# SiLU by tanh on ScalarE and a product on GpSimd, tile by tile, in a fused graph and state-space kernel

### What is the reference?

```python
x = x + relu(a_norm @ layernorm(x) @ W.T + b)
h = layernorm(x) @ W_fc1.T + b_fc1
u, z = split(h @ W_in.T)
u = silu(conv4(u) + conv_b)              # SiLU of u
dt, B, C = split(u @ W_xproj.T)
delta = softplus(dt @ W_dt.T + b_dt)
s = exp(delta * A) * s + delta * u * B   # per row, a scan
y = (sum over states of s * C) + u * D
y = y * silu(z)                          # SiLU of z
x = x + (y @ W_out.T) @ W_fc2.T + b_fc2
```

### What was edited?

SiLU(x) is computed as (x/2)(1 + tanh(x/2)). ScalarE takes each tile of u and z from PSUM: a tanh of half the argument into a tile th, half the argument itself into the destination, and 1 added to th; GpSimd multiplies the two in place, SILU_LAG = 4 units later. There is one th, so a tanh waits for the product of the tile before. The biases are halved once in the setup. Tables are loaded by hand around the two runs of softplus terms in a chunk (log before, tanh after). In the first chunk's prologue SiLU goes tile by tile too. The delta products of GpSimd stay 12 units behind; the columns of C keep two chunks in place of eight, and many slots move.

```diff
-Z_HIGH_AT = [96, 101, 109, 118]
-SKIP_AT = [[78, 95, 106, 114], [14, 21, 32, 42]]
-DBC_AT = [85, 86, 87, 88, 89, 90, 92, 93]
-C_AT = 99
-DT_LOW_AT = [103, 107, 111, 115]
-GNN_AT = [0, 1, 2, 3, 4, 5, 6, 7, 8, 11, 12, 19, 24, 27, ...
+Z_HIGH_AT = [94, 108, 112, 114]
+SKIP_AT = [[78, 86, 110, 117], [14, 21, 32, 42]]
+DBC_AT = [87, 88, 89, 90, 91, 91, 92, 93]
+C_AT = 98
+DT_LOW_AT = [100, 102, 104, 106]
+GNN_AT = [0, 1, 2, 4, 4, 6, 7, 11, 11, 19, 19, 26, 28, 29, ...
-UD_AT = [[78, 90, 104, 115], [14, 23, 32, 42]]
-SILU_U_AT = [46, 66, 79, 93]
-SILU_Z_AT = [40, 60, 117, 3]
+UD_AT = [[78, 86, 95, 119], [14, 23, 32, 42]]
+DU_AT = [[x + 12 for x in DT_LOW_AT], [x + 12 for x in DT_HIGH_AT]]
+SILU_AT = sorted([(x + 1 + ACT_LAG, 0, "z", i) for i, x in enumerate(Z_LOW_AT + Z_HIGH_AT)] +
+                 [(x + ACT_LAG, 1, "u", i) for i, x in enumerate(CONV_AT)])
+SILU_LAG = 4
...
+            def silu(dst, use):
+
+                pool.wait_ge(tanh_ready, use)
+                nc.gpsimd.tensor_tensor(dst, dst, th[:], ALU.mult).then_inc(silu_done, 1)
...
+            def halves(dst, bias, use, first=False):
+
                 src = take()
-                nc.scalar.activation(u[:, i, :], src[:], ACT.Identity, bias=convb[:, i:i + 1]).then_inc(a_free, 1)
+                if not first:
+                    act.wait_ge(silu_done, use - 1)
+                nc.scalar.activation(th[:], src[:], ACT.Tanh, bias=bias, scale=0.5).then_inc(act_self, 1)
+                v = me.next()
+                nc.scalar.activation(dst, src[:], ACT.Identity, bias=bias, scale=0.5).then_inc(a_free, 1)
+                act.wait_ge(act_self, v)
+                nc.scalar.activation(th[:], th[:], ACT.Copy, bias=1.0).then_inc(tanh_ready, 1)
...
-            def silu_of_z(half):
-                for q in (2 * half, 2 * half + 1):
-                    nc.scalar.activation(zs[:, q, :], zs[:, q, :], ACT.Silu).then_inc(silu_z, 1)
-
-            def silu_of_u(tiles):
-                for i in tiles:
-                    nc.scalar.activation(u[:, i, :], u[:, i, :], ACT.Silu).then_inc(silu_u, 1)
...
                 if y in DT_LOW_AT:
                     if y == DT_LOW_AT[0]:
+                        log_tables()
                         act.wait_ge(drive_ready, k * UNITS + NS * G + DRIVE_FREE)
                     softplus_terms(DT_LOW_AT.index(y))
+                    if y == DT_LOW_AT[-1]:
+                        tanh_tables()
```

More of the change, by code:

```diff
@@ L76 @@
 ACT_LAG = 8
-POOL_LAG = 12
 Y_AT = [[65, 68, 71, 74], [0, 3, 6, 9]]
@@ L85 @@
 Z_LOW_AT = [22, 30, 40, 50]
-Z_HIGH_AT = [96, 101, 109, 118]
-SKIP_AT = [[78, 95, 106, 114], [14, 21, 32, 42]]
-DBC_AT = [85, 86, 87, 88, 89, 90, 92, 93]
-C_AT = 99
-DT_LOW_AT = [103, 107, 111, 115]
-GNN_AT = [0, 1, 2, 3, 4, 5, 6, 7, 8, 11, 12, 19, 24, 27, 28, 29, 32, 33, 34, 37, 38, 39, 42, 43, 44, 47, 48, 49, 52, 55, 56, 57,
-          63, 64, 65, 66, 69, 70, 71, 72, 73, 74, 75, 76, 81, 82, 83, 89, 90, 91, 92, 93, 94, 97, 98, 99, 100, 102, 103, 104, 105,
-          107, 108, 110]
+Z_HIGH_AT = [94, 108, 112, 114]
[3 more added lines that the diff above has]
+DT_LOW_AT = [100, 102, 104, 106]
+GNN_AT = [0, 1, 2, 4, 4, 6, 7, 11, 11, 19, 19, 26, 28, 29, 29, 32, 33, 34, 34, 38, 38, 39, 41, 43, 43, 44, 46, 48, 49, 49, 51, 52,
+          59, 60, 61, 62, 64, 64, 66, 66, 69, 69, 71, 72, 73, 73, 75, 75, 76, 81, 82, 83, 83, 88, 97, 97, 99, 99, 101, 102, 103, 105,
+          105, 107]
 assert len(GNN_AT) == NV and GNN_AT[NJ] > GNN_AT[NJ - 1] + 5
-UD_AT = [[78, 90, 104, 115], [14, 23, 32, 42]]
-SILU_U_AT = [46, 66, 79, 93]
-SILU_Z_AT = [40, 60, 117, 3]
+UD_AT = [[78, 86, 95, 119], [14, 23, 32, 42]]
+DU_AT = [[x + 12 for x in DT_LOW_AT], [x + 12 for x in DT_HIGH_AT]]
 X1_AT = [100, 101, 102, 103, 122, 123, 124, 125]
@@ L103, with silu_use @@
 XO_AT = 60
+SILU_AT = sorted([(x + 1 + ACT_LAG, 0, "z", i) for i, x in enumerate(Z_LOW_AT + Z_HIGH_AT)] +
+                 [(x + ACT_LAG, 1, "u", i) for i, x in enumerate(CONV_AT)])
+SILU_LAG = 4
+def silu_use(k, name, i, last=False):
+    order = [e[2:] for e in SILU_AT if not (last and e[2] == "u")]
+    return CT + k * 2 * CT + order.index((name, i)) + 1
 STORE_OUT_AT = 31
@@ L216, in build @@
         dbc = sb("dbc", T)
-        ccol = sb("ccol", NCH * TB, NS)
+        ccol = sb("ccol", 2 * TB, NS)
+        th = sb("th", T)
         bcast = sb("bcast", B_SLOTS, T)
@@ L286, in build @@
         ud_ready = sem("ud_ready")
-        silu_u = sem("silu_u")
-        silu_z = sem("silu_z")
+        tanh_ready = sem("tanh_ready")
+        silu_done = sem("silu_done")
         c_ready = sem("c_ready")
@@ L486, in chunk @@
                             drive_of(k, g, s, q)
[L487 to L490, removed]
+                            for at, _, name, i in SILU_AT:
+                                if x == at + SILU_LAG and not (last and name == "u"):
+                                    silu(u[:, i, :] if name == "u" else zs[:, i % G, :], silu_use(k, name, i, last))
+                            if x in DU_AT[1]:
+                                delta_du(k, G + DU_AT[1].index(x))
+                            if x in DU_AT[0] and not last:
+                                delta_du(k + 1, DU_AT[0].index(x))
                             if x == XO_AT and not last:
@@ L495, in _ @@
             start_out(0)
+            for i in range(CT):
+                silu(u[:, i, :], i + 1)
             for i in range(G):
@@ L521, in _ @@
             nc.scalar.activation(amat[:], amat[:], ACT.Exp).then_inc(act_const, 1)
+            nc.scalar.activation(convb[:], convb[:], ACT.Copy, scale=0.5)
             src = take()
-            nc.scalar.activation(bin_c[:], src[:, 0:2 * CT], ACT.Copy).then_inc(a_free, 1)
+            nc.scalar.activation(bin_c[:, 0:CT], src[:, 0:CT], ACT.Copy)
+            nc.scalar.activation(bin_c[:, CT:2 * CT], src[:, CT:2 * CT], ACT.Copy, scale=0.5).then_inc(a_free, 1)
             for i in range(CT):
@@ L550, in _ @@
             act.wait_ge(dve_const, 4 + 4 * CT)
-            me = Tally(2 * CT)
+            me = Tally(4 * CT)
             def gnn_out_first():
@@ L577, in in_out, with conv_out @@
                 act.dma_start(pre_dram[i * P:(i + 1) * P, bass.ds(k * T + TAPS - 1, T)], upre[:]).then_inc(pre_stored, 16)
-            def conv_out(i):
+            def halves(dst, bias, use, first=False):
                 src = take()
-                nc.scalar.activation(u[:, i, :], src[:], ACT.Identity, bias=convb[:, i:i + 1]).then_inc(a_free, 1)
+                if not first:
[5 more added lines that the diff above has]
+                nc.scalar.activation(th[:], th[:], ACT.Copy, bias=1.0).then_inc(tanh_ready, 1)
+            def conv_out(i, use, first=False):
+                halves(u[:, i, :], convb[:, i:i + 1], use, first)
             def dbc_out(k):
@@ L591, in c_out @@
                 src = take()
-                nc.scalar.activation(ccol[:, bass.ds(k * TB, TB), :],
+                nc.scalar.activation(ccol[:, bass.ds((k % 2) * TB, TB), :],
                                      src[:].rearrange("p (b e) -> p b e", b=TB)[:, :, R + NS:R + 2 * NS],
@@ L607, in softplus_terms, with log_tables, tanh_tables, z_out @@
                 nc.scalar.activation(du[:, i, :], du[:, i, :], ACT.Ln, bias=1.0).then_inc(soft_ready, 1)
[L609 to L613, removed]
+            def log_tables():
                 nc.scalar.preload_act_table_set("natural_log_exp_and_others")
-            def silu_of_z(half):
-                for q in (2 * half, 2 * half + 1):
-                    nc.scalar.activation(zs[:, q, :], zs[:, q, :], ACT.Silu).then_inc(silu_z, 1)
-            def silu_of_u(tiles):
-                for i in tiles:
-                    nc.scalar.activation(u[:, i, :], u[:, i, :], ACT.Silu).then_inc(silu_u, 1)
+            def tanh_tables():
+                nc.scalar.preload_act_table_set("exp_and_others")
+            def z_out(c, use):
+                halves(zs[:, c % G, :], bin_c[:, CT + c:CT + c + 1], use)
             def skip_term(g, q):
@@ L654, in beside @@
                     if y == DT_HIGH_AT[0]:
+                        log_tables()
                         act.wait_ge(drive_ready, k * UNITS + DRIVE_FREE)
                     softplus_terms(G + DT_HIGH_AT.index(y))
+                    if y == DT_HIGH_AT[-1]:
+                        tanh_tables()
                 if y - 1 in Z_LOW_AT:
@@ L659, in beside @@
                         act.wait_ge(d_full, d_use(k, 1, D_GROUP - 1, first, last) + 1)
-                    z_out(Z_LOW_AT.index(y - 1))
+                    z_out(Z_LOW_AT.index(y - 1), silu_use(k, "z", Z_LOW_AT.index(y - 1), last))
                 if y - 1 in Z_HIGH_AT:
@@ L663, in beside @@
                         act.wait_ge(d_full, d_use(k, 0, D_GROUP - 1, first, last) + 1)
[L664 to L668, removed]
+                    z_out(G + Z_HIGH_AT.index(y - 1), silu_use(k, "z", G + Z_HIGH_AT.index(y - 1), last))
                 if y in SKIP_AT[1]:
@@ L685, in beside @@
```

(33 more changed lines are left out.)

### What did one profiled run look like?

How to read it: one execution, slowest core, us unless ns; L and a number is a source line. 1 busy time by engine, 2 the same in 40 slices (tenths; PEclk the granted TensorE clock), 3 DMA queues, 4 the chain that set the end, 5 groups by cost and what they waited for, 6 DMA issues and landing times.

```text
span 2583.4 us, 38779 instructions
## 1 busy us (share of the span) xinstructions
PE 1981.3 (77%) x9128; PEld 1274.0 (49%) x9128; DVE 2220.4 (86%) x2548; ACT 1354.3 (52%) x2259; POOL 1522.2 (59%) x1266
## 2 busy tenths in 40 slices
PE   5777685889688877888788868886888776767666
PEld 5444453545464555555455545554555443435344
DVE  4577301999999999999999999999999999999997
ACT  0111114675566556666566556646665666565533
POOL 1111103866776677766776667657765776677663
PEclk9988897999899988998799979997999798877667
DMA  8799594565247525662467236732665134211110
GB/s 317 292 369 363 193 277 128 161 174 160 74 140 191 157 62 152 173 182 71 135 161 201 79 116 168 190 105 80 169 177 146 38 86 114 70 33 41 37 33 13
DMA packets 249243, 376.38 MB, mean 146 GB/s; under 512 B 29056, under 2 KB 165888, under 8 KB 244384
## 3 DMA queue, kind: packets, MB, share of 16 engines
q1 hardware_dynamic: 234912, 352.40, 46.9%
q10 hardware_dynamic: 14080, 21.24, 2.4%
HBM read 348.09 MB, written 25.44 MB: 145 GB/s over the span
## 4 chain that ended last, share of the span: by engine, by line
issue 45%; POOL 34%; DVE 7%; PE 5%; ACT 3%; DMA 3%; POOLq 1%; SPq 0%; DVEq 0%; ACTq 0%
POOL big L476 30%; DVE yT L1147 3%; DVE big L1137 3%; POOL big L464 3%; DMA taps<-pre_scratch 2%; PE bank_g L841 1%; PE bank_t L917 1%; POOLq L475 1%; PE bank_d L934 1%; ACT decay L641 1%; POOL dinv L444 1%; PE bank_a L888 1%; POOL xo L458 1%; PE bank_a L866 1%; POOL big L466 1%
## 5 line engine op out<-in xcount | busy, mean ns | idle before, releaser
L476 POOL TENSOR_TENSOR big<-big,bcast 128x512 f32<-128x512 f32 x1024 | 1297.4, 1274 | 622.4 <-DVE big L1137 613.2
L1137 DVE TENSOR_TENSOR_SCAN big<-decay,state,big 128x512 f32<-128x512 f32 x1024 | 1303.3, 1273 | 109.5 <-ACT decay L641 74.8
L641 ACT ACTIVATE decay<-big,amat 128x512 f32<-128x512 f32 x1024 | 701.8, 689 | 826.7 <-DVE big L1137 825.4
L917 PE MATMUL bank_t<-ident,big 128*128 128x128 f32 x4096 | 746.7, 312 | 432.6 <-DVE yT L1147 404.2
L917 PEld LDWEIGHTS bank_t<-ident,big 128*128 128x128 f32 x4096 | 516.5, 156 | 885.6 <-DVE yT L1147 683.9
L1147 DVE SCALAR_TENSOR_TENSOR yT<-bank_t,ccol,yT 128x512 f32<-128x512 f32 x1024 | 741.7, 724 | 7.0 <-PE bank_t L917 6.8
L841 PE MATMUL bank_g<-adj_r,big 128*128 128x256 f32 x1792 | 474.8, 393 | 1.9 <-DMA big<-xw_scratch 1.1
L841 PEld LDWEIGHTS bank_g<-adj_r,big 128*128 128x128 f32 x1792 | 325.2, 197 | 111.4 <-issue 79.4
L866 PE MATMUL bank_a<-xlnT,win_c 128*128 (+1 forms) x512 | 297.6, 670 | 0.4
L443 POOL TENSOR_TENSOR ud<-ud,mhalf 128x1 f32<-128x1 f32 x32 | 17.6, 550 | 244.4 <-DVE ud L1077 244.4
L464 POOL TENSOR_TENSOR big<-big 128x512 f32<-128x512 f32 x64 | 82.4, 1287 | 123.6 <-ACT big L607 123.6
(11 more groups left out here) (93 smaller groups left out, 1458.6 us busy)
## 6 DMA issues: line engine op xcount, KB each, us to landing
big<-in_adj SPq DMA_DIRECT2D x32, 2048.0 KB, 9.5
taps<-pre_scratch SPq DMA_DIRECT2D x256, 256.0 KB, 5.0
bcast<-b_scratch SPq DMA_DIRECT2D x256, 256.0 KB, 3.6
adj_r<-in_adjT SPq DMA_DIRECT2D x448, 128.0 KB, 3.1
big<-xw_scratch SPq DMA_DIRECT2D x448, 128.0 KB, 3.9
pre_scratch<-upre ACTq DMA_DIRECT2D x64, 256.0 KB, 6.1
adj_r<-in_adjT SPq DMA_DIRECT2D x32, 256.0 KB, 9.4
big<-in_winT SPq DMA_DIRECT2D x1, 4096.0 KB, 12.5
```

What stands on the lines that cost most here:

```text
L476: nc.gpsimd.tensor_tensor(drive[:, unit % DRV_SLOTS, :], du[:, g * G + q, :], bcast[:, s % B_SLOTS, :], ALU.mult).then_inc(drive_ready, 1)
L641: nc.scalar.activation(decay[unit % DEC_SLOTS][:], delta[:, g * G + q, :], ACT.Exp, scale=amat[:, g * G + q, s:s + 1]).then_inc(decay_read ...
L917: mm = nc.tensor.transpose(bank_t[b % T_BANKS][:, q * P:(q + 1) * P], hbuf[:, s % 2, q, b * P:(b + 1) * P], ident[:])
L1137: nc.vector.tensor_tensor_scan(hbuf[:, s % 2, q, :], decay[unit % DEC_SLOTS][:], drive[:, unit % DRV_SLOTS, :], state[:, s, g * G + q:g * ...
```

### How fast was the old version?

| what | measured |
|---|---|
| profiled execution, its own time | 2585.23 us |
| its span | 2583.4 us |
| DVE (VectorE) busy | 2220.4 us, 86% |
| PE (TensorE) busy | 1981.3 us, 77% |
| POOL (GpSimd) busy | 1522.2 us, 59% |
| ACT (ScalarE) busy | 1354.3 us, 52% |
| scans (DVE, line 1137) | 1303.3 us in 1024, idle before them 109.5 us |
| additions into yT (DVE, line 1147) | 741.7 us in 1024, idle before them 7.0 us |

### What was expected?

VectorE was taken to set the pace, with only its waits to be won: about 4 us a chunk, 32 us over eight chunks, plus some 5 us at the start, so 2584 - 37 = 2547 us, range 2522 to 2575.

### What happened to the run time?

The edit saved 2.6% of the run time.

The changed kernel takes 2518.98 us (median of 4 runs, 2517.43 to 2520.74), where the kernel before took 2585.44 us beside it (4 runs, 2582.61 to 2590.2): a ratio of 0.9741, 95% interval 0.9724 to 0.9758, or 66.5 us less. The profiled execution took 2520.74 us, its span is 2518.9 us, 64.5 us less than before.

The account below looks back on a forecast made before the run.

Parts of the forecast that it names:

- VectorE sets the pace and only its waits can be won: VectorE, 128 scans and 128 additions a chunk, seldom idles; its scans' waits, 12.2 us a chunk, are all that can be won.
- The SiLU blocks of about 3.7 us overrun ScalarE's lead of two decays: ScalarE, eight blocks a chunk: each overruns the lead by roughly 0.9 us, together 7 us, against 7.6 us measured.
- About 5 us a chunk of decay wait remain: VectorE's scans waiting for ScalarE: four table loads beside softplus and closer low softplus terms leave about 5 us a chunk.
- Transposes 1.3 us and GpSimd 2 us a chunk remain: VectorE's scans: spread adjacency products halve the transpose wait to about 1.3 us; the wait for GpSimd's drives is about 2 us.
- GpSimd's 20 us a chunk are mostly hidden by four drive slots: GpSimd: 16 more products a chunk at 1.27 us each, against 0.56 us of room per unit, mostly hidden by drive slots.
- 5 us more at the start: Before the first scan: a SiLU block over eight tiles ends ahead of it; some 5 us won there.
- the 8.3 forecast: VectorE's scan waits for decays, transposes and drives: 8.3 us a chunk remain for 12.2, about 4 us won.
- The strongest way to slower: Low-half delta products on GpSimd empty drive slots while packed softplus stalls decays: 6 us more a chunk, about 2600 us.

### Why was the prediction right on the direction and too small?

The 66.5 us have two main causes of like size: table loads that SiLU put ahead of the decays on ScalarE, and units in which TensorE had more to do than VectorE's spacing of 1.83 us allows. With the new slots alone and the old SiLU the kernel took 2551.12 us, 35 us less than before; the new SiLU takes the remaining 32 us. With nothing but the table loads taken out of the kernel before (SiLU left out, its passes kept), the scans' waits for ScalarE's decays fell from 57.2 to 2.3 us. The two gains add here, but not without limit: with no table load at all the kernel before took 2513.89 us and the changed one 2510.86 us.

The forecast was 2547 us, with a range from 2522 to 2575; the time lies 3 us under the range. Point by point:

- **VectorE sets the pace and only its waits can be won: right.** Its busy time moved from 2220.4 to 2216.2 us while the span lost 64.5 us.
- **The SiLU blocks of about 3.7 us overrun ScalarE's lead of two decays: right.** The waits of before stood at units 41, 47, 61 and 67, right behind the blocks, with 0.9 to 1.5 us each; the forecast had 0.9. They are all gone. That eight blocks of 0.9 us made the measured 7 us a chunk is partly luck: the blocks in slots 3 and 93 cost next to nothing, and the one in slot 117 about 2 us (units 118 and 120).
- **About 5 us a chunk of decay wait remain: too much.** It is (44.2 - 19.8) / 8 = 3.05 us. The forecast took the four loads that are left at the full price of a SiLU block, and added packed softplus terms. At units 14 and 25 a load beside a softplus cost only 0.3 to 0.4 us a chunk, at 109 and 115 0.75 and 0.96 us. With these loads out all four waits vanished, so the packed terms themselves made none of these waits.
- **Transposes 1.3 us and GpSimd 2 us a chunk remain: this step failed most.** Together 3.3 us were left standing and 1.2 us remained. The forecast took the wait named after GpSimd at its word and held it fixed, since GpSimd was to get more work. But in all 13 of these waits (12.8 us) the drive that the scan needed had ended 6.2 us or more before it. At the unit with the most of it (unit 96, 5.2 us) the scan waited for TensorE's transposes: with the slots alone changed and GpSimd's work the same, this wait was gone, and the waits named after transposes and drive together fell from 31.5 to 14.1 us. At unit 80 (4.4 us) it waited for ScalarE behind a SiLU block: this wait stayed in that run and went when the table loads were taken out. The cause of the rest, 3.3 us at the start of chunks, stays open. The forecast gave the emptier TensorE units 1.2 us a chunk, about 10 us in all; alone they won 35.
- **GpSimd's 20 us a chunk are mostly hidden by four drive slots: right.** Leaving the products out won 7.5 us in all, about 1 us a chunk.
- **5 us more at the start: not settled, and small.** In the two traces compared the first scan came 1.1 us earlier. Four traces with the new start have it at 441.7 to 445.7 us, two with the old one at 446.8 and 450.5 us, so 5 us are possible.

In sum (24.4 + 6.1 + 3.7) / 8 = 4.3 us of these waits a chunk remain in place of the 8.3 forecast. Over eight chunks they fell by 88.7 - 34.2 = 54.5 us where 32 were forecast. The waits of the additions, which the forecast left out, gave 4 us more, and the start in these traces 4 us less than thought; some 5 us are spread too thin to place.

The strongest way to slower, GpSimd's delta products emptying the drive slots, is real but hidden: with the loads of the changed kernel taken out, waits for the drive of 11.0 us appeared at units 119 to 122, and only 8 us of the 19.2 us of waits that vanished became time.

### What carries over to other kernels?

Before a wait is held fixed in a forecast, look at where in the schedule it stands and who released the releaser: an engine that itself waits for the waiting one is not late, whatever the label says, and what had ended 6 us before released nothing. Compare what each unit asks of every engine with the pacing engine's spacing (here 1.83 us): a function whose table must be loaded costs by the length of the piece that it makes on an engine with a lead of two, and a unit with two extra products costs by what it delays. Two tight places next to each other hide one another, so what taking away the first can win is bounded by the second.

### What did the runs show of the hardware that was not expected?

The load of a table cost ScalarE the same everywhere. The two groups of loads in the changed kernel, from the view of ScalarE's instructions by line (count, busy us, mean ns, idle before):

```profile
L644 ACT ACT_TABLE_LOAD x16 | 20.5, 1283 | 0.4
L648 ACT ACT_TABLE_LOAD x16 | 20.5, 1283 | 0.3
```

The Trainium skill, page "ScalarE: Activation LUTs", section "What ACT_TABLE_LOAD costs", gives about 1283 ns for any set; the trace agrees for the two sets used here. What was not expected is how differently the same 1283 ns end: 0.3 us of VectorE's time a chunk at unit 14, 0.96 at unit 115, and none in the kernel before behind the SiLU block in slot 93, beside the crowded units of TensorE. With only the slots changed, so that these units were emptier, 2.4 us of decay wait appeared behind that block, at unit 94.
